# First attention: queries and keys turned by DMA transposes from the second group on, and the value sums copied by ScalarE

**Profile.** The page is one execution under the profiler, slowest core; times in us unless marked ns, Lnnn a source line. Parts: engine busy times, 40 slices in busy tenths (PEclk is TensorE's granted clock), DMA queues, the critical chain, the costliest instruction groups (busy, mean ns, idle before and its releaser), DMA issues. The chain is left out here.

```text
span 508.2 us, 9419 instructions; the slowest of 8 cores (497.0 to 508.2 us)
## 1 busy us (share of the span) xinstructions
PE 403.8 (79%) x3281; PEld 259.0 (51%) x3281; DVE 350.9 (69%) x1157; ACT 301.3 (59%) x579; POOL 179.0 (35%) x311
## 2 busy tenths in 40 slices
PE   0893896889989999898776567399999999996235
PEld 0483463545454454454345234287877777664013
DVE  3658596898898988977333776676666656662693
ACT  1346773898787887887311667436555655562464
POOL 7100059634836637303340043224343443211100
PEclk9955797799999999999976888889999999999656
DMA  8960166759600000000002000010000000000000
GB/s 172 355 165 1 35 102 135 72 78 247 126 2 3 3 1 2 1 1 2 1 29 86 1 1 0 6 49 1 2 2 1 1 2 1 2 0 1 1 1 31
DMA packets 65969, 21.84 MB, mean 43 GB/s; under 512 B 53939, under 2 KB 63562, under 8 KB 65922
## 3 DMA queue, kind: packets, MB, share of 16 engines
q1 hardware_dynamic: 64650, 19.77, 17.5%
q10 hardware_dynamic: 1272, 1.48, 1.3%
HBM read 17.76 MB, written 3.48 MB: 42 GB/s over the span
## 5 line engine op out<-in xcount | busy, mean ns | idle before, releaser
L1017 ACT ACTIVATE heads_e<-heads_psB 128x512 f32<-128x512 f32 (+3 forms) x160 | 85.9, 560 | 24.4 <-PE heads_psB L1188 22.7
L2022 ACT ACTIVATE attn_e<-attn_masked_scores,attn_negm 128x709 f32<-128x709 f32 (+5 forms) x96 | 58.6, 612 | 50.0 <-DVE attn_negm L2069 50.0
L2069 DVE CUSTOM_DVE_ANT_0 attn_masked_scores<-attn_psS,attn_mask 128x709 f32<-128x709 f32 (+5 forms) x96 | 49.3, 560 | 23.8 <-PE attn_psS L2156 13.9
L1188 PE MATMUL heads_psB<-heads_qT,heads_kT 98*128 98x197 bf16 (+2 forms) x320 | 56.7, 267 | 8.0 <-ACT heads_e L1017 7.9
L1069 DVE CUSTOM_DVE_ANT_0 heads_masked<-heads_psA,raw_mask 128x454 bf16<-128x454 f32 (+3 forms) x128 | 50.7, 423 | 13.9 <-PE heads_psA L1177 13.7
L1177 PE MATMUL heads_psA<-heads_kT,heads_qT 96*128 96x454 bf16 (+6 forms) x256 | 56.6, 305 | 1.5 <-ACT heads_qT L993 1.0
L1205 PE MATMUL heads_psO<-heads_e,heads_v 128*32 128x197 f32 (+5 forms) x640 | 50.1, 371 | 1.4 <-POOL heads_e L973 1.4
L1064 DVE TENSOR_REDUCE heads_mpart<-heads_psA 128x1 f32<-128x512 f32 x64 | 41.4, 651 | 3.1 <-PE heads_psA L1177 3.0
L973 POOL TENSOR_SCALAR_AFFINE_SELECT heads_e<-heads_e 128x512 f32<-128x512 f32 (+1 forms) x48 | 27.3, 607 | 40.0 <-ACT heads_e L1017 40.0
L1188 PEld LDWEIGHTS heads_psB<-heads_qT,heads_kT 98*128 98x128 bf16 x320 | 26.7, 99 | 27.1 <-ACT heads_qT L997 10.5
L1177 PEld LDWEIGHTS heads_psA<-heads_kT,heads_qT 96*128 96x128 bf16 (+1 forms) x256 | 20.0, 103 | 29.6 <-DVE heads_mpart L1064 14.1
(11 more groups left out here) (380 smaller groups left out, 972.5 us busy)
## 6 DMA issues: line engine op xcount, KB each, us to landing
front_w<-in_L_ffn_w SPq DMA_DIRECT2D x2, 1024.0 KB, 15.3
q_scratch<-qkv_o SPq DMA_DIRECT2D x6, 256.0 KB, 2.2
raw_raw<-q_scratch SPq DMA_DIRECT2D x32, 48.0 KB, 2.9
front_w<-in_L_ffn_w_gate SPq DMA_DIRECT2D x1, 1024.0 KB, 11.5
front_w<-in_L_ffn_w_up SPq DMA_DIRECT2D x1, 1024.0 KB, 15.1
front_w<-in_L_ffn_w_down SPq DMA_DIRECT2D x1, 1024.0 KB, 14.0
all_wc<-in_L_attn_Wc SPq DMA_DIRECT2D x1, 1024.0 KB, 11.3
all_wq<-in_L_attn_Wq SPq DMA_DIRECT2D x2, 512.0 KB, 12.4
```

Source lines behind the costliest of these rows:

```text
L1017: act.activation(e[:, s, r, B_AT[u]:B_AT[u] + B_COLS[u]], psB[:, (r + u) % 2, 0:B_COLS[u]], ACT.Exp, scale=HD ** -0.5).then_inc(s_exp, 1)
L1188: last = pe.matmul(psB[:, (r + u) % 2, at:at + cols], kT[:, s, j * P:(j + 1) * P], qT[:, r, q0:q0 + cols], start=True, stop=True)
L2022: act.activation(e[0:rows, s, hh, E_AT[j]:E_AT[j] + w], masked[0:rows, u % 4, 0:w], ACT.Exp, bias=negm[0:rows, s, u:u + 1], scale=-1.0, ac ...
L2069: dve.tensor_tensor_reduce(masked[0:rows, u % 4, 0:w], psS[0:rows, b0:b0 + w], mask[0:rows, K_AT[j]:K_AT[j] + w], -1.0, 3e38, ALU.add, ALU ...
```

**Starting point.**

| | us |
|---|---|
| time, median of 3 runs | 506.49 (505.45 to 511.72) |
| time of the profiled execution: span of its slowest core, core 7 | 508.2 |
| spans of its 8 cores | 497.0 to 508.2 |

**Task.**

```python
def _L0_attn_ref(x, Wqkv, Wproj, lambda_q1, lambda_k1, lambda_q2, lambda_k2):
    ...
    qkv = x @ Wqkv
    q = qkv[..., :2 * Hx].reshape(Bx, 2 * NQ, Sx, HD)
    k = qkv[..., 2 * Hx:2 * Hx + G].reshape(Bx, NKV, Sx, HD)
    v = qkv[..., 2 * Hx + G:].reshape(Bx, NKV, Sx, HD)
    k = jnp.repeat(k, 2 * NQ // NKV, axis=1)
    v = jnp.repeat(v, NQ // NKV, axis=1)
    scores = jnp.einsum('bhqd,bhkd->bhqk', q, k) / math.sqrt(HD)
    causal = jnp.tril(jnp.ones((Sx, Sx), dtype=bool))
    scores = jnp.where(causal, scores, -jnp.inf)
    aw = jax.nn.softmax(scores, axis=-1)
    ...
    aw = aw[:, :, 0] - lam * aw[:, :, 1]
    attn = jnp.einsum('bhqk,bhkd->bhqd', aw, v) * (1.0 - LAMBDA_INIT)
    attn = jnp.transpose(attn, (0, 2, 1, 3)).reshape(Bx, Sx, Hx)
    y = attn @ Wproj
    y = jnp.transpose(y, (0, 2, 1)).reshape(Bx, Sx, Hx)
    return y @ Wproj
```

**Patch.** From the second group on SP turns a group's stacks by six DMA transposes, from SBUF to SBUF, one for each 128-token tile: five blocks (four queries and the key) of 128 columns each. The stack is widened to 128 columns, and the columns past the parts are zeroed once. Turned queries and keys lie in one double-buffered tile. The turns by PE, the query copies of ACT and the key copies of DVE stay only in the first group. ACT instead of DVE copies the value sums. The loads of the groups are issued between the transposes; the output weights of the second attention and its value bias, 1.5 MB, are loaded in the first feed-forward stage and no longer at the end of the load list in the first attention. To make room in SBUF two small tiles of the embedding are laid into the raw heads' tile.

```diff
-        self.stack = k.sb(ctx, "stack", [P, 2, NT, 5, ST], BF16)
+        self.stack = k.sb(ctx, "stack", [P, 2, NT, 5, P], BF16)
...
+        pool.memset(self.stack[:, :, :, :, 96:P], 0.0).then_inc(self.s_init, 1)
+        pool.wait_ge(self.s_init, 2)
         pool.memset(self.stack[:, :, :, 4, 96:98], 1.0).then_inc(self.s_init, 1)
-        pool.wait_ge(self.s_init, 2)
+        pool.wait_ge(self.s_init, 3)
...
-        qT = sb("qT", [ST, QH, TP], BF16)
-        kT = sb("kT", [ST, 2, TP], BF16)
+        qkT = sb("qkT", [P, 2, QH + 1, TP], BF16)
+        qT, kT = qkT[:, :, 0:QH, :], qkT[:, :, QH, :]
...
+        s_turned = [sem(f"stack_turned{s}") for s in range(2)]
+        turns = lambda g: 16 * NT * ((g + 1) // 2)
...
+                def turn_group(g):
+
+                    s = g % 2
+                    sp.wait_ge(front.s_split, g + 1)
+                    if g >= 2:
+                        sp.wait_ge(s_B, 20 * (g - 1))
+                    for c in range(NT):
+                        sp.dma_start_transpose(out=qkT[:, s, :, c * P:(c + 1) * P],
+                                               in_=stack[:, s, c, :, :].rearrange("p r n -> p (r n)")).then_inc(s_turned[s], 16)
+
                 sp.wait_ge(front.s_stored, 48 * TILES)
-                for g in range(GROUPS):
-                    if tiles_read(g) > EARLY_TILES:
-                        front.load_group(sp, g)
+                assert tiles_read(1) <= EARLY_TILES < tiles_read(2)
+                front.load_group(sp, 2)
+                turn_group(1)
+                front.load_group(sp, 3)
+                front.load_group(sp, 4)
+                turn_group(2)
+                front.load_group(sp, 5)
+                front.load_group(sp, 6)
+                turn_group(3)
+                front.load_group(sp, 7)
+                turn_group(4)
                 k.load_attn1(sp)
+                for g in range(5, NG):
+                    turn_group(g)
+                k.wait_attn1(sp)
...
-                        pool.wait_ge(s_Q, 4 * g + 4)
+                        if g:
+                            pool.wait_ge(s_turned[s], turns(g))
+                        else:
+                            pool.wait_ge(s_Q, QH)
                         front.split(pool, g + 2, front.s_step)
...
+                def o_copy(g, half):
+
+                    if half == 0:
+                        act.wait_ge(s_pv, g + 1)
+                    c0, c1 = ((0, 512), (512, T))[half]
+                    act.activation(oT[:, c0:c1], psO[:, half, 0:c1 - c0], ACT.Copy).then_inc(s_oT, 1)
...
-                            if u == 1 and (n + 3 < 4 * NG):
-                                q_out(n + 3, (r + 3) % 4)
+                            if u == 1 and n + 3 < QH:
+                                q_out(n + 3, n + 3)
                             if u == M_STEP - 1 and (n + 1 < 4 * NG):
-                                m_out(n + 1, (r + 1) % 4)
+                                m_out(n + 1)
+                            if r == 0 and u in (1, 3) and g >= 2:
+                                o_copy(g - 2, u // 2)
...
+                for g in range(NG, NG + 2):
+                    for half in range(2):
+                        o_copy(g - 2, half)
...
-                def o_copy(g, half):
-
-                    if half == 0:
-                        dve.wait_ge(s_pv, g + 1)
-                    c0, c1 = ((0, 512), (512, T))[half]
-                    dve.tensor_copy(oT[:, c0:c1], psO[:, half, 0:c1 - c0]).then_inc(s_oT, 1)
...
-                def k_out(g, s):
-                    dve.wait_ge(s_K, g + 1)
-                    dve.tensor_copy(kT[:, s, :], psQ[0:ST, 0:TP]).then_inc(s_kT, 1)
+                def k_out():
+                    dve.wait_ge(s_K, 1)
+                    dve.tensor_copy(kT[0:ST, 0, :], psQ[0:ST, 0:TP]).then_inc(s_kT, 1)
...
-                            if r == 0 and u in (2, 4) and (g >= 2):
-                                o_copy(g - 2, u // 2 - 1)
...
-                        if r == 0 and (g + 1 < NG):
-                            k_out(g + 1, 1 - s)
...
-                        pe.wait_ge(s_qT, n + 1)
+                        if n < QH:
+                            pe.wait_ge(s_qT, n + 1)
+                        elif r == 0:
+                            pe.wait_ge(s_turned[s], turns(n // QH))
...
-                        last = pe.matmul(psA[0:rows, bank, at:at + cols], qT[0:96, r, Q_AT[i]:Q_AT[i] + rows], kT[0:96, s, k0:k0 + cols],
+                        last = pe.matmul(psA[0:rows, bank, at:at + cols], qT[0:96, s, r, Q_AT[i]:Q_AT[i] + rows], kT[0:96, s, k0:k0 + cols],
...
-                        last = pe.matmul(psB[:, (r + u) % 2, at:at + cols], kT[:, s, j * P:(j + 1) * P], qT[:, r, q0:q0 + cols],
+                        last = pe.matmul(psB[:, (r + u) % 2, at:at + cols], kT[0:ST, s, j * P:(j + 1) * P], qT[0:ST, s, r, q0:q0 + cols],
                                          start=True, stop=True)
...
-                            if u == 2 and has_q:
-                                if r == 1:
-                                    pe.wait_ge(s_split, g + 2)
-                                    pe.wait_ge(s_kT, g + 2)
-                                turn_q((r + 3) % 4, s if r == 0 else 1 - s)
+                            if u == 2 and n + 3 < QH:
+                                turn_q(n + 3)
...
-                            pe.wait_ge(s_mT, n + 2)
-                            turn_k(g + 1, 1 - s)
...
-                            if has_q:
-                                pe.wait_ge(s_qT, n + 4)
...
+                if not second:
+                    k.load_late(sp)
+                    sp.wait_ge(k.s_wc, 32)
```

More of the change, by code:

```diff
@@ L54, in __init__ @@
         self.s_attn1, self.s_ffn1 = self.sem(ctx, "attn1_loaded"), self.sem(ctx, "ffn1_rows_loaded")
+        self.s_wc = self.sem(ctx, "late_rows_loaded")
         self.ident = self.sb(ctx, "ident", [P, P], BF16)
@@ L92, in place_attn1 @@
         self.wq, self.wk = self.sb(ctx, "wq", [P, DC, 16, DK], F32), self.sb(ctx, "wk", [P, DC, 16, DK], F32)
-        self.wv, self.wc = self.sb(ctx, "wv", [P, DC, 16, DK], F32), self.sb(ctx, "wc", [P, PAIRS, D], F32)
+        self.wv = self.sb(ctx, "wv", [P, DC, 16, DK], F32)
         self.bq, self.bk = self.sb(ctx, "bq", [P, PAIRS], F32), self.sb(ctx, "bk", [P, PAIRS], F32)
-        self.bv, self.bc = self.sb(ctx, "bv", [P, 16 * DK], F32), self.sb(ctx, "bc", [P, D], F32)
+        self.bc = self.sb(ctx, "bc", [P, D], F32)
         self.slot_col, self.slot_row = self.sb(ctx, "slot_col", [P, 2], F32), self.sb(ctx, "slot_row", [P, 2, P], F32)
@@ L100, in place_parts @@
         ctx, self.stage = self.ctx, "all_"
+        self.wc, self.bv = self.sb(ctx, "wc", [P, PAIRS, D], F32), self.sb(ctx, "bv", [P, 16 * DK], F32)
         self.wq_parts, self.wk_parts = [[self.sb(ctx, f"{w}_{n}", [P, 2, DC, 2, DK], F32) for n in PARTS] for w in ("wq", "wk")]
@@ L121, in load_attn1 @@
                  (self.slot_row[:, 1, :], a["slot_positions"][1:2, :].to_broadcast([P, P])),
-                 (self.bv[:, :], a["L1_attn_bv"].rearrange("h d -> (h d)").rearrange("(a n) -> a n", a=1).to_broadcast([P, 16 * DK])),
-                 (self.bc[:, :], row("L1_attn_bc").to_broadcast([P, D])),
-                 (self.wc[:, :, :], a["L1_attn_Wc"].rearrange("(m p) n -> p m n", p=P))]
+                 (self.bc[:, :], row("L1_attn_bc").to_broadcast([P, D]))]
         for w, n in ((self.wq, "L1_attn_Wq"), (self.wk, "L1_attn_Wk"), (self.wv, "L1_attn_Wv")):
@@ L134, in load_attn1, with wait_attn1, load_late @@
             sp.dma_start(dst, src, allow_slow_non_contiguous=True).then_inc(self.s_attn1, 16)
-        sp.wait_ge(self.s_attn1, 16 * (len(loads) + len(columns)))
+        self.attn1_loads = len(loads) + len(columns)
+    def wait_attn1(self, sp):
+        sp.wait_ge(self.s_attn1, 16 * self.attn1_loads)
+    def load_late(self, sp):
+        sp.dma_start(self.bv[:, :], self.a["L1_attn_bv"].rearrange("h d -> (h d)").rearrange("(a n) -> a n", a=1).to_broadcast([P, 16 * DK])).then_inc(self.s_wc, 16)
+        sp.dma_start(self.wc[:, :, :], self.a["L1_attn_Wc"].rearrange("(m p) n -> p m n", p=P)).then_inc(self.s_wc, 16)
     def load_ffn1(self, sp):
@@ L291, in stage_embed @@
         LEAD = TEXT_AT % P
-        ids, mk = [sb(n, [VOC, TXT]) for n in ("ids", "mk")]
+        room = front.heads.raw[:, :, :, :, :].rearrange("p g c t d -> p (g c t d)")
+        ids, mk = [room[0:VOC, n * TXT:(n + 1) * TXT] for n in range(2)]
         oh, win = [sb(n, [VOC, NX * P]) for n in ("oh", "win")]
@@ L992, in q_out, with m_out @@
                     act.wait_ge(s_Q, n + 1)
-                    act.activation(qT[0:96, r, :], psQ[0:96, 0:TP], ACT.Copy).then_inc(s_qT, 1)
-                def m_out(n, r):
+                    act.activation(qT[0:96, 0, r, :], psQ[0:96, 0:TP], ACT.Copy).then_inc(s_qT, 1)
+                def m_out(n):
                     act.wait_ge(s_M, n + 1)
```

(30 more changed lines are left out.)

**Estimate beforehand.** Three engines pass score banks with little slack; DVE, relieved least, bounds the gain: 1.6 us plus some 0.3 us of waits for 7 groups, 12 to 13 us. So 506.5 - 12 = 495 us, 8 in 10 between 486 and 518.

**After the run.** Slower: a run takes 1.6% more time than it did.

The changed kernel took 517.01 us (median of 4 runs, 515.55 to 518.66) against 509.11 us before (median of 4, 505.45 to 512.47): the ratio is 1.0155, 95% interval 1.0106 to 1.0204, so it is about 1.5% slower. The profiled execution spans 502.5 to 514.8 us on its cores, before 497.0 to 508.2 us.

The account below looks back on a forecast made before the run.

Parts of the forecast that it names:

- the one slower outcome that was priced: First attention loop: transposes at 25 us a group set the pace, 7 x about 5 us more, 540 us; slower by over 2%: 0.24.
- a few us once: Fifth period of the first attention: projection weights may queue ahead of the transposes, costing a few us once.
- the whole forecast gain: First attention: 1.6 us plus some 0.3 us of waits for each of 7 groups, 12 to 13 us.
- the engine with the smallest relief: First attention: DVE loses 1.6 us per group, against 2.5 us for PE and 2.2 us for ACT, so it bounds the gain.
- some 0.3 us for waits: DVE, per group: its 2.2 us of waits for six key turns goes, some 0.3 us for each of 7 groups.
- expected to land mostly in time: Six transposes per group, 0.98 MB, take some 8 to 14 us against about 10 us until the third head row; close.

**Why the prediction was wrong.**

The forecast was 495 us, 12 us under the kernel before. The changed kernel took 517.0 us against 509.1 us, 1.5% more. That this still lies within the 486 to 518 us given is luck: the one slower outcome that was priced, 540 us, came from slow transposes, and these were fast enough.

**What made it slower, the step that failed first.** The prediction said that the projection weights of the second attention might queue ahead of one group's transposes, "a few us once", and gave no working for it. They did queue, but SP issues its DMAs in order, and on core 4 it needed 22.3 us (153.00 to 175.28 us; 19.0 to 22.8 us over the 8 cores) to issue the 3.5 MB that stand ahead of the fifth set of transposes, more than a whole 18.7 us period. The transposes had a slot of about half a period and came some 12 us late. PE stood for 10.8 us, and with it DVE and ACT, whose score banks come from PE. The period took 32.47 us instead of 18.74; over the 8 cores the mean was 31.47 us, so the late set cost 12.7 us, as much as the whole forecast gain. The changed kernel with nothing but the weights moved behind the last transposes took 502.6 us against 507.5 us before: faster by 1.0%, where the changed kernel as it was built was slower by 1.5%. The order of issue on SP is the main cause of the outcome. The kernel before already showed the price: issuing the weights (5.0 MB there) held SP for 29.5 us on core 7, from 105.7 to 135.2 us. It cost nothing, as SP had nothing else to issue until 264.6 us, and the periods stayed at 20.06 to 20.08 us.

Not all of the 13.7 us on core 4 is waiting. The windows of the changed kernel around the wait (window, length, busy us of PE, PEld, DVE, ACT, POOL; clock; DMA share, GB/s):

```profile
174.00:184.00 10.00, 0.00 (x0) 0.00 (x0) 0.81 (x3) 0.00 (x0) 2.12 (x7) 0.68 0.73 120
184.00:188.00 4.00, 3.41 (x19) 0.97 (x22) 2.01 (x6) 0.82 (x2) 0.00 (x0) 0.50 0.02 5
188.00:192.00 4.00, 4.00 (x38) 2.21 (x30) 1.48 (x9) 2.15 (x5) 0.00 (x0) 0.60 0.00 0
192.00:196.00 4.00, 4.00 (x50) 2.01 (x48) 3.83 (x20) 3.02 (x7) 0.32 (x1) 1.00 0.00 0
```

PE did nothing for ten microseconds, from the full clock (1.00, 2.4 GHz) in the steady periods, and was granted 0.50, the 1.2 GHz level, from 184 to 188 us; from 192 to 196 us it was back at 1.00. The rest of the long period over the 10.8 us, 2.9 us, falls in this stretch; how much of it is the lower clock and how much the three engines starting up again was not separated.

**The gain per period, right in direction and wrong in its reason.** The prediction took DVE, the engine with the smallest relief, as the bound and expected about 1.9 us less per period: 1.03 us for the copies of the value sums, 0.56 us for the key copy and some 0.3 us for waits. Measured were 1.33 us (20.06 to 18.73 us) in a steady period. But the copies of the value sums gave none of it. With the transposes and these copies still on DVE the period was 18.52 us; in the kernel before, moving the copies to ACT alone made it 20.55 us instead of 20.06 and the time 0.9% longer. ACT's work is not spread evenly over the four head rows. The copies fall in the first row, where ACT then has 4.5 us of work (five exponentials of 0.56 us, maxima 0.76 us, copies 0.60 and 0.33 us), while DVE starts on the next row after 3.6 us; and what DVE gains in that row is lost in the next, which takes it 7.5 us (199.80 to 207.26 us on core 4) instead of the 6.8 us of the kernel with the transposes and the copies left on DVE (6.7 us before the change). In the kernel before, with ACT still copying the queries too, it was the first row itself that grew, from 5.0 to 5.5 us. The transposes alone gave 1.54 us, more than the 0.56 us of key copy and some 0.4 us of waits (2.2 us in six periods) that they took from DVE. So DVE alone did not bound the period. The transposes also took 2.5 us of turns from PE and 3.2 us of query copies from ACT, and the rows fit a period bounded by the score banks handed between the three engines; how much each of the three reliefs gave was not tested apart.

Even without the late set the 12 us were not reached: with the weights behind the last transposes the kernel gained 4.9 us (507.5 to 502.6 us). Its loop, from POOL's first diagonal cut to the last, became 6.5 us shorter in the mean of the 8 cores (136.84 to 130.39 us): steady periods gave 1.3 us and not 1.9 us, the third period gave 0.35 us, the last 0.2 us, and two cores lost over 3 us in the fifth.

**The transposes in time, mostly right.** They were expected to land mostly in time, 8 to 14 us for a group by the rate of a plain load. Each lands 2.7 us (median) after its issue, and SP needs 7.9 us for the six of a group, 1.28 us each, so the last lands some 9.3 us after the first issue began (an estimate: 7.9 - 1.28 + 2.7). The time was right, but it was the issues on SP, one behind the other, that set the pace, and the prediction had no such term. It fits into the 9 to 10 us of half a period with little to spare, and the small waits in other periods agree with this: with the weights moved every core lost 0.4 to 1.7 us in the third period, and two of eight cores over 3 us in the fifth.

The Trainium skill, page "VectorE: DVE Perf Modes", section "The three transpose paths", gives 1309 ns for a 128x128 transpose by DMA against 390 ns by TensorE. The trace agrees that PE is the quicker one for one block, six turns having taken about 0.5 us; here one DMA of five blocks took 1.28 us of SP and 2.7 us to land. The period became shorter all the same, by 1.54 us with the transposes alone, as the DMA runs beside the three engines. The Trainium skill, page "DMA: Bandwidth & Descriptors", section "Latency and other measured facts", gives 261 GB/s for DMA transposes in one kernel; here 0.98 MB in 7.9 us of issue make 124 GB/s, so for these transposes the measurement decides. At that rate the DMA share was 0.63 (core 2 of the changed kernel, 176 to 184 us, 123 GB/s), so 124 GB/s is what SP's issues asked for and not the most that the engines were seen to move.

**What to carry to other kernels.**

When work with a deadline is put on a DMA queue, list everything that the issuing engine has to issue before it, with the issue times of the trace, and compare their sum with the slack: bulk loads that cost nothing while nobody stood behind them can cost a whole period. Before moving an operation to an engine with idle time, look at the very stretch of the loop into which it goes; ACT, 82% busy on average before the change (16.39 of 20 us), was the last one in that stretch. Test the parts of a joint change apart, since here one gained, one lost a little, and an order of issue hid both.

**What the runs showed that was not expected.**

- Issuing can take long: in the changed kernel on core 4 the two 512 KB loads of one weight held SP for 4.67 to 5.73 us, and one load of a 1 KB column 3.11 us, while the 256 KB load at the head of the list took 0.59 us. What in the queue sets this was not tried.
- A DMA transpose of [128 x 640] bf16 in SBUF held SP for 1.19 to 2.95 us over the 8 cores, 1.25 to 1.28 us in the median, about twice the 0.54 to 0.71 us of most plain loads of a group's heads.
- The slow transposes go with packets on the queues that the profile lists as "instruction", by that name the loading of the program's code. Over the three kernels with transposes and their 8 cores, 54 of 1008 transposes held SP for more than 1.7 us, and before each of the 54 a packet of 8 or 16 KB had started there at most 0.7 us earlier. Of the 810 transposes without such a packet none was slow, but 144 had one and were not slow either, and no run changed the loading of code, so a cause isn't shown.
- After a stand of 10.8 us PE was granted 0.50 of its clock until about 190 us, 5 us and more into its work; in the kernel with the weights moved, the 5 us window in which a wait of 1.85 us ended was granted 0.66.
